# Weight scales of a graph-attention kernel: peaks summed over partitions by a matmul with ones, one scale step per matrix

## The edit

The maximum over partitions (`partition_all_reduce` on GpSimd, once for Q and K, once for V and F) becomes a sum over partitions of each partition's peak: a TensorE product of a 128 x 128 matrix of ones with the column of peaks. The sum is divided by 128 (`W_UP`) and rounded down to a power of two. Each matrix has its own scale step. Wq is first in ScalarE's DMA queue, Wv stands between the two loads of x; Wk is last. The copies of x into `resid` move behind the first normalisations on ScalarE, the bias products move ahead of all slots on TensorE, `out_bias` is made earlier on VectorE, and the four early residual additions are spread over slots 0 to 3. The peak of F is taken in slot -1, its scales in slot 1, its halves ahead of slots 2 and 3.

```diff
-W_UP = 8.0
+W_UP = 128.0
...
+        peak_sum = [ps_scores[0][:, 0, 0:1], ps_scores[0][:, 1, 0:1], ps_scores[1][:, 0, 0:1], ps_ctx[:, 0:1]]
...
@@ sync
             load_x(0, 0)
+            load_w(2, Wv)
             load_x(1, 1)
-            load_w(0, Wq)
-            load_w(2, Wv)
...
@@ gpsimd
-                if g == FIRST + EARLY:
-                    pool.wait_ge(s_out_bias, 1)
-                    pool.wait_ge(s_kept, EARLY)
-                    for m in range(EARLY):
-                        nc.gpsimd.tensor_tensor(resid[:, m * H:(m + 1) * H], resid[:, m * H:(m + 1) * H],
-                                                out_bias[:, :], ALU.add).then_inc(s_resid, 1)
...
+                if 0 <= g < EARLY:
+                    done(pool, s_kept, g)
+                    nc.gpsimd.tensor_tensor(resid[:, g * H:(g + 1) * H], resid[:, g * H:(g + 1) * H], out_bias[:, :],
+                                            ALU.add).then_inc(s_first_resid, 1)
...
-            first_slots(slot, FIRST, FIRST + 2)
-
-            pool.wait_ge(s_peak, 4)
-            nc.gpsimd.partition_all_reduce(peak_qk_all[:, :, :], peak_qk[:, :, :], P, RMAX).then_inc(s_peak_all, 1)
-            first_slots(slot, FIRST + 2, FIRST + EARLY)
-            pool.wait_ge(s_peak, 6)
-            nc.gpsimd.partition_all_reduce(peak_vf_all[:, :], peak_vf[:, :], P, RMAX).then_inc(s_peak_all, 1)
-            run_slots(slot, FIRST + EARLY)
+            run_slots(slot, FIRST)
@@ scalar
+            load_w(0, Wq)
             for i, b in enumerate((bq, bk)):
...
-            for i, w in ((1, Wk), (3, Wf)):
...
+            load_w(3, Wf)
+            load_w(1, Wk)
...
                 chunk(0)
-                chunk(1)
                 if g == FIRST + EARLY:
                     matrix_hi(2)
+                chunk(1)
+                chunk(2)
+                if g == FIRST + EARLY:
                     matrix_hi(1)
-                chunk(2)
...
+            first_slots(slot, FIRST, FIRST + 3)
             act.wait_ge(s_bv, 16)
             nc.scalar.copy(bv_wide[:, :, :], b_raw[:, 2, :].unsqueeze(2).broadcast_to([P, C, P])).then_inc(s_bv_wide, 1)
-
-            first_slots(slot, FIRST, FIRST + EARLY)
+            keep(0)
+            keep(1)
             matrix_hi(0)
-
-            act.wait_ge(s_b_up, 2)
-            first_slots(slot, FIRST + EARLY, FIRST + EARLY + 1)
+            keep(2)
+            keep(3)
+            first_slots(slot, FIRST + 3, 2)
             matrix_hi(3)
-            run_slots(slot, FIRST + EARLY + 1)
+            run_slots(slot, 2)
@@ vector
+            def with_bias(i):
+                dve.wait_ge(s_b_peak, 1)
+                dve.wait_ge(s_w_peak, i + 1)
+                nc.vector.scalar_tensor_tensor(peak[:, i:i + 1], b_peak[:, i:i + 1], 1.0 / 16, w_peak[:, i:i + 1],
+                                               ALU.mult, ALU.add).then_inc(s_peak[i], 1)
+
+            def scales(i, step):
+                one = slice(i, i + 1)
+                dve.wait_ge(s_peak_sum[i], 1)
+                nc.vector.tensor_scalar(size[:, one], peak_sum[i], 1.0 / W_UP, 2.0 ** -40, ALU.mult,
+                                        ALU.max).then_inc(s_scale, 1)
+                dve.wait_ge(s_scale, 2 * step + 1)
+                nc.vector.tensor_scalar(pow2[:, one].bitcast(U32), size[:, one].bitcast(U32), 0x7F800000, None,
+                                        ALU.bitwise_and).then_inc(s_scale, 1)
+                dve.wait_ge(s_scale, 2 * step + 2)
+                nc.vector.reciprocal(w_scale[:, one], pow2[:, one]).then_inc(s_w_scale[i], 1)
...
+                if g == 1:
+                    scales(3, 3)
...
                 chunk(0)
+                if g == FIRST + EARLY:
+                    rest(2)
+                    scales(1, 2)
+                    up_bias(1)
...
+                chunk(2)
                 if g == FIRST + EARLY:
-                    rest(2)
                     rest(1)
...
+                if g == FIRST + EARLY + 1:
+                    matrix_peak(3, peak[:, 3:4], s_peak[3])
...
             dve.wait_ge(s_bqk, 32)
...
+            matrix_peak(0, w_peak[:, 0:1], s_w_peak)
+            with_bias(0)
+            scales(0, 0)
+            up_bias(0)
+            matrix_peak(2, peak[:, 2:3], s_peak[2])
             rest(0)
...
+            scales(2, 1)
+            first_slots(slot, FIRST + 2, FIRST + 3)
+            matrix_peak(1, w_peak[:, 1:2], s_w_peak)
+            with_bias(1)
+            dve.wait_ge(s_bvwf, 1)
+            dve.wait_ge(s_bf, 16)
+            nc.vector.tensor_tensor(out_bias[:, :], ps_ctx[:, 0:H], bf_rows[:, :], ALU.add).then_inc(s_out_bias, 1)
+            first_slots(slot, FIRST + 3, 3)
             rest(3)
-            run_slots(slot, FIRST + EARLY + 1)
+            run_slots(slot, 3)
@@ tensor
+            def sum_peak(i):
+                pe.wait_ge(s_peak[i], 1)
+                nc.tensor.matmul(peak_sum[i], ones[:, :], peak[:, i:i + 1], start=True, stop=True).then_inc(s_peak_sum[i], 1)
...
+            pe.wait_ge(s_ones_w, 1)
+            sum_peak(0)
             pe.wait_ge(s_weights[3], 16)
             pe.wait_ge(s_bv_wide, 1)
...
+            bias_through(0)
+            sum_peak(2)
+            bias_through(1)
+            bias_through(2).then_inc(s_bvwf, 1)
+            sum_peak(1)
+            run_slots(slot, FIRST)
```

More of the change, by code:

```diff
@@ L13 @@
 AX_X = mybir.AxisListType.X
-RMAX = bass.bass_isa.ReduceOp.max
 P = 128
@@ L73, in gnn_kernel @@
         out_bias = sb("out_bias", [P, H], F32)
[L74 to L78, removed]
+        ones = sb("ones", [P, P], F32)
+        peak = sb("peak", [P, 4], F32)
+        w_peak = sb("w_peak", [P, 2], F32)
+        b_peak = sb("b_peak", [P, 2], F32)
         size = sb("size", [P, 4], F32)
         pow2 = sb("pow2", [P, 4], F32)
-        pow2_inv = sb("pow2_inv", [P, 4], F32)
         w_scale = sb("w_scale", [P, 4], F32)
@@ L129, in gnn_kernel @@
         s_store = [sem(f"s_store{i}") for i in range(2)]
-        s_ident = sem("s_ident")
-        s_peak = sem("s_peak")
-        s_peak_all = sem("s_peak_all")
+        s_exponent = sem("s_exponent")
+        s_ones_w = sem("s_ones_w")
+        s_b_peak = sem("s_b_peak")
+        s_w_peak = sem("s_w_peak")
+        s_peak = [sem(f"s_peak{i}") for i in range(4)]
+        s_peak_sum = [sem(f"s_peak_sum{i}") for i in range(4)]
         s_scale = sem("s_scale")
         s_consts = sem("s_consts")
-        s_w_scale = sem("s_w_scale")
+        s_w_scale = [sem(f"s_w_scale{i}") for i in range(4)]
         s_b_up = sem("s_b_up")
@@ L152, in gnn_kernel @@
         s_resid = sem("s_resid")
+        s_first_resid = sem("s_first_resid")
         s_mask = sem("s_mask")
@@ L182, in landed, with resid_ready @@
                 eng.wait_ge(semaphore, turn_no * 16 + 16)
+        def resid_ready(eng, m):
+            if m < EARLY:
+                eng.wait_ge(s_first_resid, m + 1)
+            else:
+                eng.wait_ge(s_resid, m - EARLY + 1)
         def has(g):
@@ L263, in slot @@
                     done(sp, s_h, g + NORM_AHEAD)
-                    early = g < FIRST + EARLY
-                    done(sp, s_kept if early else s_resid, g + NORM_AHEAD)
+                    if g + NORM_AHEAD < EARLY:
+                        done(sp, s_kept, g + NORM_AHEAD)
+                    else:
+                        resid_ready(sp, g + NORM_AHEAD)
                     load_x(n + 4, parity)
@@ L285, in _ @@
             pool.dma_start(bf_rows[:, :], bf.rearrange("(a n) -> a n", a=1).broadcast_to([P, H])).then_inc(s_bf, 16)
[L286 to L290, removed]
+            nc.gpsimd.memset(exponent[:, :], -0.5).then_inc(s_exponent, 1)
+            nc.gpsimd.memset(ones[:, :], 1.0).then_inc(s_ones_w, 1)
             nc.gpsimd.memset(v_hi[:, :, :, D:V1], 1.0).then_inc(s_ones, 1)
             def slot(g, s):
-                if g == FIRST + EARLY:
-                    pool.wait_ge(s_out_bias, 1)
-                    pool.wait_ge(s_kept, EARLY)
-                    for m in range(EARLY):
-                        nc.gpsimd.tensor_tensor(resid[:, m * H:(m + 1) * H], resid[:, m * H:(m + 1) * H],
-                                                out_bias[:, :], ALU.add).then_inc(s_resid, 1)
                 t = g - TURN_BEHIND
@@ L324, in slot @@
                     done(pool, s_h, m - 4)
+                    if m == 0:
+                        pool.wait_ge(s_exponent, 1)
                     nc.gpsimd.tensor_tensor(rstd[:, col], var_eps[:, col], exponent[:, :], ALU.pow).then_inc(s_rstd, 1)
@@ L337, in slot, with load_w @@
                     place = m % RING * H
+                    if m == EARLY:
+                        pool.wait_ge(s_out_bias, 1)
                     nc.gpsimd.tensor_tensor(resid[:, place:place + H], x_in[:, parity, a, :], out_bias[:, :],
                                             ALU.add).then_inc(s_resid, 1)
-            first_slots(slot, FIRST, FIRST + 2)
-            pool.wait_ge(s_peak, 4)
```

(95 more changed lines are left out.)

## The computation

```python
h = jnp.maximum(_layernorm(x, axis=-1), 0.0)          # x: 128 graphs x 128 tokens x 384
q, k, v = _heads(h @ Wq + bq), _heads(h @ Wk + bk), _heads(h @ Wv + bv)   # 6 heads of 64
scores = jnp.einsum('bhqd,bhkd->bhqk', q, k) / np.sqrt(64)
probs = jax.nn.softmax(scores + jnp.where(adj, 0.0, NEG)[:, None], axis=-1)
ctx = jnp.einsum('bhqk,bhkd->bhqd', probs, v)
out = x + (merge_heads(ctx) @ Wf + bf)
```

## The kernel as it stood

| | |
|---|---|
| time, median of 3 | 985.23 us (985.2 to 985.9) |
| the profiled execution's own time | 984.17 us |
| its span | 982.3 us |
| TensorE matmul busy | 929.8 us (95%) |
| VectorE busy | 840.8 us (86%) |
| ScalarE busy | 629.0 us (64%) |
| GpSimd busy | 645.4 us (66%) |
| TensorE busy from 0 to 80 us, by tens | 0.00, 3.94, 0.00, 5.73, 6.88, 6.83, 7.98, 9.71 us |
| TensorE busy, 100 to 900 us | 800.00 us of 800 |

### Its profile

How to read it: one execution, slowest core, us unless ns; L and a number is a source line. 1 busy time by engine, 2 the same in 40 slices (tenths; PEclk the granted TensorE clock), 3 DMA queues, 4 the chain that set the end, 5 groups by cost and what they waited for, 6 DMA issues and landing times.

```text
span 982.3 us, 27870 instructions
## 1 busy us (share of the span) xinstructions
PE 929.8 (95%) x10374; PEld 692.6 (71%) x10374; DVE 840.8 (86%) x1816; ACT 629.0 (64%) x1546; POOL 645.4 (66%) x1036
## 2 busy tenths in 40 slices
PE   1579999999999999999999999999999999999985
PEld 0357777777777777777777777777777777777763
DVE  3459999999898998989898998989898998989883
ACT  2357676666667676666667676666667676666661
POOL 2467767677676767677676767677676767677621
PEclk9699999999999999999999999999999999999997
DMA  6048988998999889898999989998998889888865
GB/s 163 16 73 159 180 172 153 173 179 170 162 175 176 167 160 176 163 175 166 184 157 170 179 170 163 164 185 163 163 176 176 167 160 176 175 162 166 158 117 125
DMA packets 460358, 157.48 MB, mean 160 GB/s; under 512 B 425872, under 2 KB 460176, under 8 KB 460224
## 3 DMA queue, kind: packets, MB, share of 16 engines
q1 hardware_dynamic: 458528, 154.33, 84.0%
q10 hardware_dynamic: 1600, 1.18, 0.4%
q0 software_dynamic: 96, 0.20, 0.1%
HBM read 29.82 MB, written 25.17 MB: 56 GB/s over the span
## 4 chain that ended last, share of the span: by engine, by line
PE 91%; DVE 1%; DMA 1%; POOL 1%; ACT 1%; issue 0%; SPq 0%; POOLq 0%; DVEq 0%; ACTq 0%
PE ps_proj L211 76%; PE ps_scores L604 8%; PE ps_ctx L648 2%; PE ps_ctx L650 2%; PE ps_ctx L652 2%; DMA c_turned<-c_half 1%; POOL resid L298 1%; DMA p_turned<-p_half 0%; ACT ps_scores L404 0%; DVE qk_lo L441 0%; DVE w_lo L428 0%; ACT h_rows L379 0%; DVE y_out L501 0%; POOL c_half L307 0%; DVE masked L466 0%
## 5 line engine op out<-in xcount | busy, mean ns | idle before, releaser
L211 PE MATMUL ps_proj<-h_turned,w_hi 128*128 128x256 f16 x2304 | 396.1, 275 | 13.2 <-DVE w_lo L428 11.3
L211 PE MATMUL ps_proj<-h_turned,w_lo 128*128 128x256 f16 x1152 | 315.6, 274 | 0.0
L370 ACT ACTIVATE qk_hi<-ps_proj,b_up 128x256 f16<-128x256 f32 x384 | 179.9, 470 | 164.5 <-PE ps_proj L211 164.4
L211 PEld LDWEIGHTS ps_proj<-h_turned,w_hi 128*128 128x128 f16 x2304 | 207.7, 98 | 50.3 <-issue 15.3
L441 DVE SCALAR_TENSOR_TENSOR qk_lo<-ps_proj,b_up,qk_hi 128x256 f16<-128x256 f32 x384 | 183.1, 477 | 64.0 <-ACT qk_hi L370 64.0
L404 ACT ACTIVATE ps_scores<-masked,neg_max 128x128 f32<-128x128 f32 x768 | 232.4, 358 | 3.2 <-DVE neg_max L472 3.0
L305 POOL CAST c_half<-context 128x384 f16<-128x384 f32 x128 | 64.6, 504 | 238.0 <-DVE context L509 238.0
L211 PE MATMUL ps_proj<-w_hi,h_turned 128*128 128x384 f16 x768 | 189.4, 329 | 10.7 <-DVE qk_lo L441 5.5
L211 PE MATMUL ps_proj<-w_hi,c_turned 128*128 128x384 f16 x768 | 190.2, 330 | 8.4 <-DMA c_turned<-c_half 8.4
L397 ACT ACTIVATE v_hi<-ps_proj 128x384 f16<-128x384 f32 x128 | 63.2, 494 | 131.4 <-PE ps_proj L211 131.4
L338 POOL TENSOR_TENSOR resid<-x_in,out_bias 128x384 f32<-128x384 f32 x124 | 123.7, 997 | 9.9
(11 more groups left out here) (61 smaller groups left out, 1616.3 us busy)
## 6 DMA issues: line engine op xcount, KB each, us to landing
x_in<-in_x_dram SPq DMA_DIRECT2D x64, 384.0 KB, 3.9
out_dram<-y_out SPq DMA_DIRECT2D x64, 384.0 KB, 3.0
adj_in<-in_adj_dram SPq DMA_DIRECT2D x64, 32.0 KB, 2.6
h_turned<-h_half SPq DMA_TRANSPOSE x128, 4.0
p_turned<-p_half SPq DMA_TRANSPOSE x128, 4.6
c_turned<-c_half SPq DMA_TRANSPOSE x128, 2.9
w_raw<-in_L_gnn_Wq_dram SPq DMA_DIRECT2D x1, 576.0 KB, 9.6
w_raw<-in_L_gnn_Wk_dram ACTq DMA_DIRECT2D x1, 576.0 KB, 11.1
```

What stands on the lines that cost most here:

```text
L211: last = nc.tensor.matmul(o, w, m, start=start and i == 0, stop=stop and i == len(pairs) - 1)
L370: nc.scalar.activation(qk_hi[:, parity, a, c, :], proj_bank(g, c)[:, 0:PAIR], ACT.Identity, bias=b_up[:, a, c:c + 1]).then_inc(s_chunk_hi[ ...
```

## Forecast, written ahead of the run

TensorE was taken to bound the steady part, with gains only ahead of it: first scores 22 us earlier, less about 3 us for F and under 1 us for scale steps, net about 20 us. Predicted 965 us, range 959 to 972.

## Timing with the edit

Change in run time: -2.1%.

| | before | after |
|---|---|---|
| time, median | 985.23 us | 964.24 us (5 runs, 963.29 to 965.07) |
| the profiled execution's own time | 984.17 us | 965.03 us |
| its span | 982.3 us | 963.2 us |
| first scores on the chain | 57.43 us | 36.28 us |
| the scores of slot 4 on the chain | 82.83 us | 63.56 us |

The ratio is 0.9785, with a 95% interval of 0.9772 to 0.9799: about 21 us less. Between the two profiled executions 19.1 us of span are gone, and the scores of slot 4 come 82.83 - 63.56 = 19.3 us earlier. The rest is scatter between executions: the profiled one lies 1.1 us under the median of the kernel before and 0.8 us over that of the changed one. From slot 4 on both kernels take a slot every 7.13 us, so the whole difference between the traces lies in the first 83 us.

What follows compares the result with a forecast made beforehand.

Steps and rivals of the forecast that it cites:

- The steady part gives nothing: Steady slots, bounded by TensorE: each takes the same matmuls after the change, so no time is gained there.
- GpSimd's stalls of 7.00 and 5.90 us delay the projections: Weight preparation: GpSimd idles 7.00 us after its first reduction and 5.90 us before its second, while first and V projections wait.
- The first projection at 17.5 us: Pipeline fill: first projection at about 17.5 us instead of 30.67, from K's matrix landing at about 15.4 plus a 1.4 us peak.
- From there to the first scores about 17 us of matmuls at the low clock, and up to 3 us for the halves of V and K: First projection to first scores: this work puts the first scores at about 35 us, 22 us earlier.
- The four additions leave the chain: Early slots: GpSimd's four residual additions, 4.97 us on the chain before, go one to a slot and leave it.
- F's preparation gives back about 3 us: First slots: F's peak, scales and halves move in, where the chain runs through VectorE and ScalarE; about 3 us lost.
- The sum: Whole kernel: first scores 22 us earlier, about 3 us back for F, under 1 us for VectorE's scale steps; net about 20.
- In-order queues now wait for late small loads: Fill, slower case: queues wait for small loads or K's peak, first projection no earlier, F adds 4 us: 989 us; chance 0.02.

## Review

### Why the prediction was right, and where its steps missed

The main cause of the 21 us: GpSimd stood still around each of its two reductions over partitions, although a reduction itself is a record of 0.4 us, and with the sums on TensorE those stalls are gone. With nothing but the two sums moved to TensorE the old kernel took 967.7 us instead of 985.1; with two reductions that nobody reads put back into GpSimd's queue the changed kernel took 981.6 us instead of 964.2. Both ways the stalls are worth 17.4 us, give or take about 2 us by the 95% intervals (in the traces, by the scores of slot 4, 15.2 and 16.5 us). What is left for the new order of work is 3.5 us: 967.7 less 964.2, or 985.1 less 981.6. Why GpSimd stands still there is not shown by any run.

Step by step:

- "The steady part gives nothing": right. TensorE's matmuls were busy for all of 100 to 900 us before and after, at 7.13 us a slot.
- "GpSimd's stalls of 7.00 and 5.90 us delay the projections": the right mechanism, with two of its four stalls. The forecast named the idle time behind the first reduction and ahead of the second; the old kernel also had 5.59 us ahead of the first and 6.78 us behind the second. With two reductions put back that nobody reads, each costs a stall on either side, 5.6 to 7.2 us each, 26.8 us for two, and a stall ahead of one needs no data to wait for. What stands behind it in the queue pays: the row halves that the projections read, and the normalisation behind which ScalarE keeps the halves of K. The Trainium skill, in "GPSIMD Engine Reference", section 2.1 "Instruction dispatch", says that the first call to a freshly loaded kernel pays about 6 us for loading its code, with no visible instruction in the profile. The trace agrees in size: 5.64 us without any instruction ahead of the first reduction that waits for nothing. That code is loaded in this time is not shown here, and a first call alone would not account for the 7.10 us ahead of the second reduction.
- "The first projection at 17.5 us": missed; it started at 21.25 us. The prediction took it from the landing of Wk at 15.4 us plus one peak, and left out what stood ahead of that peak in VectorE's queue. Wk landed as assumed, 12.0 us after its issue at 3.5, but VectorE works in order and came to K's peak only at 19.34 us. It had waited until 12.21 us for the 1.5 KB bias of K, and then had the peaks of Q and V, their scales, Q's low half and one graph's statistics ahead of it. The bias was only the name of that wait: with the small loads first VectorE waited for Wq until 11.64 us, and the kernel took 963.4 us.
- "From there to the first scores about 17 us of matmuls at the low clock, and up to 3 us for the halves of V and K": the waits were about right, 2.89 and 0.51 us for the halves, but the matmuls were sized too large. From the first projection to the first scores TensorE was busy for 11.6 us, where the old kernel had 16.9 us; the whole stretch took 36.28 - 21.25 = 15.0 us. Half of the difference is the 27 matmuls of Q: 3.1 us instead of 5.7 us before. In the old kernel TensorE had idled 11.29 us ahead of them and the granted clock was 0.50, the 1.2 GHz level, from 26 to 34 us; in the new one the pace was that of 2.4 GHz, after peak sums and bias products with gaps of 0.67 and 0.88 us. This work does not explain the pace: in the three other kernels that have it ahead of Q (the old one with only the sums moved, the changed one with the small loads first or with the old loads), TensorE stood idle just as briefly right ahead (0.32 to 0.88 us), and the first 3.4 to 5.1 us of Q still ran at the low pace. After the idle 2.89 us the clock fell: its mean was 0.71 from 26 to 30 us.
- These two misses, the first projection 3.75 us late and the stretch behind it 2.5 us shorter than forecast (15.0 us against 35 - 17.5), nearly cancel, and that is luck: the first scores came at 36.28 us where about 35 us were forecast, 21.15 us earlier instead of 22. Neither was worth its size, because from 18.4 to 30.4 us the chain runs past the first projection: one graph's statistics and normalisation, then the halves of V and K in turn on ScalarE and VectorE. The K projection started 18.2 us after VectorE began the peak of Q (12.28 us), and 18.2 and 18.5 us after it (11.64 and 11.20 us) with the small loads first and with the old loads, whether the matmuls of Q took 3.1, 5.6 or 4.9 us.
- "The four additions leave the chain": right by the traces. They held it for 4.97 us before, for 3.86 us when only the sums had moved, and are not on it after the change. Spreading them alone was not tried.
- "F's preparation gives back about 3 us": right in kind, too large in size. Its halves stand on the chain with 1.18 and 1.32 us, and the lead fell by 1.9 us, from 21.15 us at the first scores to 19.3 us at slot 4, from where it stays. By the traces alone: with only the sums moved, where F's halves stay ahead of the first slots, the first scores and those of slot 4 are 25.4 us apart as before, in the changed kernel 27.3 us.
- The sum: 22 us earlier, less 3, less under 1, is 18 to 19 us, which the forecast rounded up to about 20. The traces show 19.3 us at slot 4 and the medians 21.0 us, so the 965 us were met in part because the first scores, 1.3 us later than forecast, and the smaller price of F, 1.1 us, offset each other.
- "In-order queues now wait for late small loads", the reason given for a slower kernel: that wait was there, 4.99 us on VectorE, but even with it the first projection came 9.4 us earlier than before.
- The loads in order of use, which the forecast gave no term of their own: worth nothing that can be measured. With the old order of the loads the kernel took 963.4 us.

### What to carry to other kernels

Price a GpSimd reduction over partitions by the idle time on both sides of it and by what stands behind it in that queue, not by its record; two records of 0.4 us were worth 17.4 us here. If a sum will do where a maximum was used, a TensorE product with ones takes about 0.56 us, and VectorE read the result from 0.6 us after its start (14.05 and 14.65 us for Q). And before a load is moved up, see whether the engine that waits for it would only wait for the next one: with the two 1.5 KB loads moved ahead of Wq, Wq landed at 11.6 us instead of 6.1, and the wait was renamed rather than shortened.

### What the runs showed of the hardware

- The return from a reduction is as dear as the way in: after each of the two that nobody reads a cast still ran (0.57 us), and then the next two-input operation came 7.24 and 6.81 us later, with nothing in the profile that the engine waited for.
- The Trainium skill, in "GPSIMD Engine Reference", section 4.1 "Engine selection", gives a reduction along the partitions to GpSimd. For one to four columns, where a sum serves, the measurement here decides otherwise: 967.7 us with the products on TensorE against 985.1 us.
- The granted clock's column can miss a low stretch. With the small loads first it read 1.00 from 18 to 30 us, yet the 27 matmuls of Q took 5.6 us from 20.81 us on, the pace of the 0.50 stretch of the kernel before; in the changed kernel the same 27, behind the same work, took 3.1 us. With the old loads the column also read 1.00, and Q kept the low pace until 24.2 us. Why one start was slow and the other not stays open.
